# Perceiver block with six shifted transformer layers on eight cores: the residual's first half added in the bank of the output product, and a last maximum taken in two halves

## The edit

The first half of X enters the output product's bank as a product with the identity matrix (128 x 256, f32), issued on PE between the two groups of transposes of the second attention half. The addition by DVE goes; the statistics and the norm of the first half read the bank in place of X, and ACT copies the bank to X once the first normed half is written. POOL's last addition and DVE's addition of the feed-forward part now wait for that copy. WARM goes from 12 to 10. In the cross-attention the last of the 16 maxima is taken in two instructions over two banks each, and the first two turned scores wait for one each.

```diff
--- before.py
+++ after.py
@@ -21,7 +21,7 @@
 AHEAD = 7
 
 
-WARM = 12
+WARM = 10
 WARM_A = (14, 2)
 WARM_START = (8, 6)
 
@@ -560,9 +560,11 @@
 
             n = part_no[(c, g)]
             dve.wait_ge(part_done, n + 1)
-            nc.vector.tensor_reduce(partmax[:, g, :, c], score[:], AX.X, ALU.max).then_inc(partmax_ready, 1)
+            last = n + 1 == len(part_no)
+            for js in (slice(0, 2), slice(2, 4)) if last else (slice(0, 4),):
+                nc.vector.tensor_reduce(partmax[:, g, js, c], score[:, js], AX.X, ALU.max).then_inc(partmax_ready, 1)
             if c == NC - 1:
-                minus_largest(g, n)
+                minus_largest(g, n + last)
 
         def minus_largest(g, n):
 
@@ -805,8 +807,9 @@
         def turned_scores(n):
 
             g, p = divmod(n, PAIRS)
+            if n < 2:
+                pe.wait_ge(partmax_ready, len(part_no) + n)
             if n == 0:
-                pe.wait_ge(partmax_ready, len(part_no))
                 pe.wait_ge(qpairs_ready, 8)
                 pe.wait_ge(zeros_made, 5)
             if n >= 2:
@@ -1353,6 +1356,8 @@
                 src = out_of("g0")[:, 0:256].rearrange("p (i r) -> p i r", i=2)[:, :, 0:LN_ROWS]
                 nc.scalar.copy(by_column[:], src).then_inc(columns_ready.sem, 1)
                 act.wait_ge(columns_ready.sem, 1)
+            act.wait_ge(ln_normed.sem, ln_normed.at(l, 1))
+            nc.scalar.copy(X[:, 0:256], out_bank(l, 0)[:, 0:256]).then_inc(x_added.sem, 1)
             act.wait_ge(turned.sem, turned.at(l, turn_no["n1"] + 1))
             for k in (2, 3):
                 ins = nc.scalar.activation(xt[:, k], bank("n1")[:, (k - 2) * P:(k - 1) * P], ACT.Identity, bias=norm_bias(l, k),
@@ -1428,7 +1433,7 @@
             nc.gpsimd.tensor_tensor(rstd[:], steady[:], minus_half[:, 0:1], ALU.pow).then_inc(rstd_ready.sem, 1)
 
             if l + 1 == DEPTH:
-                pool.wait_ge(ln_normed.sem, ln_normed.at(l, 1))
+                pool.wait_ge(x_added.sem, x_added.at(l, 2))
                 nc.gpsimd.tensor_tensor(X[:], X[:], OUTER[:], ALU.add).then_inc(outer_added.sem, 1)
 
         for l in range(DEPTH):
@@ -1565,16 +1570,14 @@
             dve.wait_ge(shifted.sem, shifted.at(l, 1))
             nc.vector.bn_stats(stats[:, 6:12], shift_bank)
             dve.wait_ge(chunk_done.sem, chunk_done.at(l, unit_end["wo"]))
-            nc.vector.tensor_tensor(X[:, 0:256], out_bank(l, 0)[:, 0:256], X[:, 0:256], ALU.add).then_inc(x_added.sem, 1)
-            dve.wait_ge(x_added.sem, x_added.at(l, 2))
-            nc.vector.bn_stats(stats[:, 0:6], X[:, 0:256]).then_inc(stats_ready.sem, 1)
+            nc.vector.bn_stats(stats[:, 0:6], out_bank(l, 0)[:, 0:256]).then_inc(stats_ready.sem, 1)
             dve.wait_ge(stats_ready.sem, stats_ready.at(l, 1))
             nc.vector.bn_aggr(meanvar[:], stats[:]).then_inc(stats_ready.sem, 1)
             dve.wait_ge(stats_ready.sem, stats_ready.at(l, 2))
             nc.vector.tensor_scalar(steady[:], meanvar[:, 1:2], 1e-5, None, ALU.add).then_inc(stats_ready.sem, 1)
             dve.wait_ge(stats_ready.sem, stats_ready.at(l, 3))
             dve.wait_ge(rstd_ready.sem, rstd_ready.at(l, 1))
-            for h, src in enumerate((X[:, 0:256], shift_bank)):
+            for h, src in enumerate((out_bank(l, 0)[:, 0:256], shift_bank)):
                 cols = slice(256 * h, 256 * h + 256)
                 nc.vector.tensor_scalar(xn[:, cols], src, meanvar[:, 0:1], rstd[:, 0:1], ALU.subtract, ALU.mult).then_inc(ln_normed.sem, 1)
             dve.wait_ge(turned.sem, turned.at(l, turn_no["n0"] + 1))
@@ -1609,6 +1612,7 @@
                                         ALU.add).then_inc(x_new.sem, 1)
                 return
             dve.wait_ge(half_done.sem, half_done.at(l, 2))
+            dve.wait_ge(x_added.sem, x_added.at(l, 2))
             nc.vector.tensor_tensor(X[:, 0:256], out_of("down")[:, 0:256], X[:, 0:256], ALU.add).then_inc(x_new.sem, 1)
             dve.wait_ge(chunk_done.sem, chunk_done.at(l, unit_end["down"]))
             nc.vector.tensor_tensor(X[:, 256:512], side_bank[:, 0:256], X[:, 256:512], ALU.add).then_inc(x_new.sem, 1)
@@ -1773,8 +1777,14 @@
                         if k == 3:
                             ins.then_inc(scored.sem, 1)
 
+            def keep_rows():
+
+                nc.tensor.matmul(out_bank(l, 0)[:, 0:256], ident[:], X[:, 0:256], start=False, stop=False)
+
             def turn_probs(a):
                 for g in range(2):
+                    if (a, g) == (1, 1):
+                        keep_rows()
                     dst = turn_bank(l, f"p{a}{'ab'[g]}")
                     pe.wait_ge(probs_normed.sem, probs_normed.at(l, 2 * a + g + 1))
                     for k in range(4):
```

## The program it belongs to

```python
def shift_tokens(t):
    a, s = jnp.split(t, 2, -1)
    s = jnp.pad(s, ((0, 0), (1, 0), (0, 0)))[:, :-1]
    return jnp.concatenate([a, s], -1)

# cross-attention: scores, their maxima over the context rows, exponentials
scores = jnp.einsum('bhqd,bhkd->bhqk', qh, kh) * scale
attn = jax.nn.softmax(scores, axis=-1)

for i in range(DEPTH):                       # DEPTH = 6
    x = attn_layer(shift_tokens(x), Wqkv[i], q_scale[i], k_scale[i], Wo[i]) + x
    x = ffn_layer(shift_tokens(x), ln_g[i], ln_b[i], W1[i], b1[i], W2[i], b2[i]) + x

def attn_layer(x, Wqkv, qs, ksc, Wo):
    ...
    out = local_attention(q, k, v)
    return out.transpose(0, 2, 1, 3).reshape(b, n, INNER) @ Wo

def ffn_layer(x, g, bln, W1, b1, W2, b2):
    mu = x.mean(-1, keepdims=True)
    var = ((x - mu) ** 2).mean(-1, keepdims=True)
    xn = (x - mu) / jnp.sqrt(var + 1e-05) * g + bln
    hg = xn @ W1 + b1
    a, gate = jnp.split(hg, 2, -1)
    return a * jax.nn.gelu(gate, approximate=False) @ W2 + b2
```

## The kernel as it stood

| | before |
|---|---|
| time, median of 3 runs | 611.28 us (606.04 to 611.62) |
| profiled execution | 608.15 us, span of its slowest core 606.4 us |
| spans of the eight cores | 584.0 to 606.4 us |
| PE busy | 583.0 us (96%) |
| DVE, ACT, POOL busy | 427.0 us (70%), 328.2 us (54%), 105.1 us (17%) |
| HBM read | 110.74 MB, 183 GB/s over the span |

### Its profile

One profiled execution on the slowest core, in us unless ns is written; L12 is line 12 of the kernel. 1 busy time (PEld: TensorE's weight loads), 2 busy tenths in 40 slices (PEclk: granted clock), 3 DMA queues, 4 the chain that ended last, 5 costly groups with the idle time before them and its releaser, 6 DMA issues.

```text
span 606.4 us, 10083 instructions; the slowest of 8 cores (584.0 to 606.4 us)
## 1 busy us (share of the span) xinstructions
PE 583.0 (96%) x3877; PEld 445.6 (73%) x3877; DVE 427.0 (70%) x636; ACT 328.2 (54%) x615; POOL 105.1 (17%) x105
## 2 busy tenths in 40 slices
PE   8999989998989999999999999999999999999997
PEld 5766667884857768877688766987688776888766
DVE  4488876767756776588774978758785778759761
ACT  4333245665334757357743786527674587536731
POOL 2310000000006300081001800045000720007010
PEclk9999999998999998899988999899988999889999
DMA  7452036226118998994589845998369954995000
GB/s 210 105 133 70 1 96 183 73 71 183 53 44 235 296 314 267 299 289 127 195 268 316 258 149 196 283 308 257 141 212 315 272 176 145 289 331 181 5 0 10
DMA packets 65850, 111.52 MB, mean 184 GB/s; under 512 B 6202, under 2 KB 18094, under 8 KB 65804
## 3 DMA queue, kind: packets, MB, share of 16 engines
q1 hardware_dynamic: 65804, 110.88, 59.5%
HBM read 110.74 MB, written 0.13 MB: 183 GB/s over the span
## 4 chain that ended last, share of the span: by engine, by line
PE 62%; ACT 5%; DVE 1%; issue 1%; DVEq 0%
PE proj L1663 14%; PE proj L1692 10%; PE proj L1679 10%; PE proj L1693 10%; PE score L1663 5%; ACT prob L1307 4%; PE proj L1652 3%; PE turnb L1758 2%; PE score L1772 1%; PE turnb L1872 1%; PE proj L1704 1%; PE turnb L1794 1%; PE turnb L1781 1%; ACT ring_hi L1346 1%; PE turnb L1833 1%
## 5 line engine op out<-in xcount | busy, mean ns | idle before, releaser
L1539 DVE TENSOR_TENSOR ring_raw_as<-ring_raw,ring_hi 128x1024 fp32r<-128x1024 f32 (+1 forms) x64 | 69.1, 1129 | 1.7 <-ACT ring_hi L1329 1.7
L1413 POOL TENSOR_TENSOR turned_half<-straight,cur_tab 128x512 f32<-128x512 f32 x24 | 33.8, 1410 | 190.2 <-ACT straight L1288 185.6
L1692 PE MATMUL proj<-ring_hi,x_hi 128*128 128x512 f32 x144 | 60.9, 423 | 0.5 <-ACT x_hi L1279 0.5
L1329 ACT CAST ring_hi<-ring_raw 128x1024 fp32r<-128x1024 f32 (+1 forms) x64 | 59.1, 981 | 2.0 <-DMA ring_raw<-in_L_ffn_Wqkv_dram 2.0
L1679 PE MATMUL proj<-ring_hi,x_lo 128*128 128x512 f32 x144 | 56.4, 406 | 0.0
L1539 DVE TENSOR_TENSOR chunk_low<-chunk,ring_hi 128x1024 fp32r<-128x1024 f32 (+1 forms) x44 | 48.8, 1153 | 1.2 <-ACT ring_hi L1329 1.2
L1421 POOL TENSOR_TENSOR rnorm<-ss,minus_half 128x8 f32<-128x8 f32 x24 | 44.5, 1853 | 2.5
L1679 PE MATMUL proj<-ring_hi,normed_lo 128*128 128x512 f32 (+1 forms) x116 | 44.3, 382 | 0.0
L1692 PE MATMUL proj<-ring_hi,normed_hi 128*128 128x512 f32 (+1 forms) x116 | 44.2, 381 | 0.0
L1307 ACT ACTIVATE prob<-score,negmax,rnorm 128x128 f32<-128x128 f32 x96 | 42.4, 462 | 3.3 <-DVE negmax L1510 3.3
L563 DVE TENSOR_REDUCE partmax<-score_a 128x4 f32<-128x2048 f32 x16 | 36.7, 2291 | 8.4 <-PE score_a L783 8.4
(11 more groups left out here) (247 smaller groups left out, 1379.3 us busy)
## 6 DMA issues: line engine op xcount, KB each, us to landing
ring_raw<-in_L_ffn_Wqkv_dram SPq DMA_DIRECT2D x24, 1024.0 KB, 6.6
ring_raw<-in_L_ffn_W_dram SPq DMA_DIRECT2D x18, 1024.0 KB, 8.3
chunk<-in_L_ffn_W_dram SPq DMA_DIRECT2D x16, 1024.0 KB, 7.7
chunk<-in_L_ffn_Wqkv_dram SPq DMA_DIRECT2D x12, 1024.0 KB, 5.6
ring_raw<-in_L_ffn_Wo_dram SPq DMA_DIRECT2D x6, 1024.0 KB, 7.5
chunk<-in_L_ffn_Wo_dram SPq DMA_DIRECT2D x6, 1024.0 KB, 8.3
ring_raw<-in_L_ffn_W_dram SPq DMA_DIRECT2D x8, 684.0 KB, 6.4
chunk<-in_L_ffn_W_dram SPq DMA_DIRECT2D x4, 684.0 KB, 5.6
```

Source lines behind the costliest of these rows:

```text
L1329: nc.scalar.copy(high_slot(g)[at], raw[g % SLOTS][at]).then_inc(chunk_high.sem, 1)
L1413: nc.gpsimd.tensor_tensor(turned_half[:, r % 2].rearrange("p (h d) -> p h d", h=HALF), straight[:, r % 2].rearrange("p (h d) -> p h d", h= ...
L1539: nc.vector.tensor_tensor(low_part[g % SLOTS][at], raw[g % SLOTS][at], high_slot(g)[at].bitcast(F32), ALU.subtract).then_inc(chunk_low.sem, 1)
L1692: nc.tensor.matmul(dst, hi_lhs[:, t], hi[:, t, 0:n], start=first and t == 0, stop=False)
```

## A guess before measuring

PE (96% busy) was taken to bound the kernel. The layers' 2.4 us and the maximum's 0.6 us sum to 3.0 us; set a little lower than the plain difference from the early median, the forecast was 607.8 us, range 603.5 to 611.5 us.

## On the chip

About level: a run takes 0.4% less time than it did.

The changed kernel takes 601.48 us (median of 20 runs), the kernel before 604.32 us (median of 20, the three times of the table ahead among them): 2.84 us by the medians. The ratio of the undisturbed runs is 0.996, 95% interval 0.9947 to 0.9972, which is 2.4 us (0.004 x 604.32; 1.7 to 3.2 us by the interval). The three times that stood ahead of the prediction (median 611.28 us) lay above 604.32 us; in the runs of this study a core's time moves with the clock granted to its TensorE by several times what the change is worth.

The account below looks back on a forecast made before the run.

Parts of the forecast that it names:

- The divided maximum: End of the cross-attention's maxima: half of the last maximum is done before PE arrives, saving some 0.6 us, once.
- the level: Whole kernel: time put a little lower than the plain difference from the three times before, at 607.8 us.
- The chain of the norm: Layer norm: addition off the chain, 0.46 us; about 0.1 us may go back; net 0.35 to 0.45 us a layer.
- The filler: Ahead of the layer norm: filler and chain end together; two warm-up products fewer let PE arrive 0.46 us earlier.
- The identity product: Attention in each layer: it falls into PE's 0.89 us gap ahead of the last transposes of the probabilities.
- one more should fit: Same 0.89 us gap: four of the output product's rows, of the same width, take 1.03 us, so another fits.
- The strongest way to the slower side: Granted clock, 0.85 in the feed-forward stage, falls further; costs over 3 us, ends about 613 us; slower by over 1%: 0.04.

## Looking back

### Why the direction was right and the time was not

**The main cause of the outcome.** The change shortens the one chain that PE waits for in each layer, from the output product to the first transpose of the normed rows, from 2.62 to 2.29 us. With this part of the change alone the kernel took 1.86 us less (584.63 against 586.49 us, mean spans of the cores with a granted clock of 0.996 or more), beside the 6 x 0.33 = 2.0 us of the traces. The divided maximum alone took off 0.65 us (585.84 us). Together that is 2.5 us, beside the measured ratio of the whole change of 0.996 (0.9947 to 0.9972), or 2.4 us.

**The step that failed: the level.** The forecast took 3.5 us off the early median: 3.0 us for the change and half a microsecond because that median lay at the upper end. Its 607.8 us and its range of 603.5 to 611.5 us were set from 611.28 us, the median of three times before. The kernel before takes 604.32 us in the median of twenty. 3.0 us off that would have been 601.3 us; 601.48 us was measured, below the range. The difference itself was not far off: 3.0 us forecast, 2.84 us by the medians and 2.4 us by the ratio. The range was cut for the difference, some microseconds, and not for the level of the kernel before, which three times spread over 5.6 us did not fix. The profile before had shown a possible reason for such a spread: in one run of it, two cores with the same program took 606.4 us at a mean granted clock of 0.950 and 584.0 us at 1.000. That the three early times were long for this reason is likely but not shown; the clock of those runs is not on record.

**The chain of the norm: the mechanism right, its size a little too large.** The forecast had the addition at 0.46 us, about 0.1 us perhaps given back by the read from PSUM, net 0.35 to 0.45 us a layer and 2.4 us in six. The addition was worth 0.46 us, but the first norm instruction went from 0.41 to 0.54 us, so 0.33 us a layer is left, just under that range, and 2.0 us in all. The cause is the operand: with X copied ahead by ACT and read in place of the bank the instruction took 0.41 us again, in the same place behind the same wait. (As a whole that kernel gained only 1.75 us on the kernel before, because in the first layer ACT's copy came late and the norm waited for it.) The Trainium skill, in "Perfetto Trace Analysis", section "Optimizing Scalar/DVE Operations", gives DVE about 60 ns of data access an instruction on SBUF and 125 ns on PSUM, and says that the latency in a profile is about twice that. Twice the difference is 130 ns, an estimate from that page, and the traces agree for this instruction (0.13 us). They do not for the statistics of the same 256 columns, which took 0.427 us from X and 0.432 us from the bank.

**The filler: a step that was wrong in its reason.** The forecast said that filler and chain end together, 294.36 and 294.28 us, and that two warm-up products fewer were needed to bring PE 0.46 us earlier. In truth the filler did not gate before: with ten warm-up products in place of twelve and nothing else changed, the time from the first DVE instruction of the norm to the first transpose stayed at 2.61 us and the kernel's time did not move (586.41 against 586.49 us). With twelve kept in the changed kernel only 0.10 us a layer was lost, 0.32 us in the first, because PE's next product starts 0.16 us before the filler's row ends. By the same 0.16 us PE was free at about 294.20 us in the kernel before, an estimate from these rows, and its transposes began at 294.43 us. So of the layers' 2.0 us the smaller filler secures about 0.8 us by the traces (0.4 us by the mean spans near full clock), and the shorter chain is the condition for all of it.

**The identity product: right that it is free, for a loose reason.** It costs nothing in the gap of 0.89 us where PE waits for the last transposes' operands: from one group of transposes to the next it is 1.52 us with it and without it. Moved behind those transposes it cost 0.37 us in each layer, and the whole kernel was then only 0.7 us faster than before (585.70 against 586.41 us). The forecast's "one more should fit" read a row with four records in 1.03 us as four products. The identity product, a single one, has two records, takes 0.60 us by its row and shortens the wait by 0.44 us (0.89 to 0.45); by the forecast's reading it was 0.26 us. It fits all the same.

**The divided maximum: right.** 0.6 us was forecast, from PE's idle time of 0.65 us; the first scores start 0.70 us earlier after the start of the last maximum, and alone the part took 0.65 us off the kernel.

**Nothing was given back at equal clock.** The strongest way to the slower side, at about 613 us, was a lower clock, since PE idles less. From one layer to the next the kernel with the layers' part of the change needs 67.44 us and the one without it 67.78 us, both on cores with a clock near 1: the 0.34 us is the norm's and all of it stays. On cores held at 0.945 to 0.955 the layers' part took 600.3 us (mean of 29 spans) and the kernel before 601.9 us (68). In the first layer's feed-forward part the profiled core of the changed kernel was granted 0.89 (222 to 255 us), that of the kernel before 0.85 (223 to 255 us). Whether the change alters how often a core is held back is not shown: 65 of 112 spans had a clock of 0.996 or more with the layers' part and 188 of 280 without it, and the clocks of the kernel before in the twenty runs are not on record. The medians of all twenty runs, 601.48 and 604.32 us, hold whatever that may cost.

### What to carry to other kernels

Predict the difference from the chain and the level from as many runs as there are, and look at the clock of the cores before trusting a median of three: here 0.05 of clock outweighs the change six to nine times. Work taken off a serial chain was paid in full here only because the engine that took it over had a gap ahead of the chain; the same product was free in one place and cost 0.37 us a layer behind the next four transposes. Check filler by removing some of it alone, since the end of its row did not tell when the next product could start, and mind what else stands in the program of the engine that takes work over: the early copy lost 1.4 us in the first layer and won 0.7 us in the other five.

### What the runs showed of the hardware

DVE's normalising instruction on 128 x 256 f32 takes 0.54 us with its operand in PSUM and 0.41 us from SBUF, while the statistics of as many columns take 0.43 us from either. With twelve warm-up products ahead of it, a transpose started 0.16 us before the modelled end of the last of them. In one run of the kernel before, cores with the same program took 606.4 us at a mean granted clock of 0.950 and 584.0 us at 1.000; over many runs it was 601.9 us at 0.945 to 0.955 and 586.5 us at 0.996 or more. One f32 product of 128x256 has two records in the trace, 0.60 us by its row, and shortened PE's wait by 0.44 us.
